# Half of the probability tiles of an attention turned by VectorE and moved through DRAM, with scores in 64-row matmuls

## What was changed

The tiles of a pair now alternate between the two heads. The first four (queries 0 to 255 of both heads) are turned by VectorE in 32x32 blocks into `blocks`, stored to a DRAM scratch `crossing` by one DMA and loaded into `moved` by four, which puts the blocks on the partitions they belong to. The last four are turned by TensorE, with one PSUM bank, and copied by ScalarE. The scores use the high and low parts unstacked, as three products per head, each of 64 rows: head 0 on partitions 0 to 63, head 1 on 64 to 127, alternating, into two banks. q and k parts are written by one full instruction each in place of halves. The product with v is issued at one step, in two halves of 256 queries, the moved one last. Some waits for weights are put at a later place.

```diff
-        q_st = sb("q_st", [P, 2, 2, S], F32R)
-        k_hi = sb("k_hi", [P, 2, 2, S], F32R)
-        k_lo = sb("k_lo", [P, 2, 2, S], F32R)
+        q_hi = sb("q_hi", [P, 2, S], F32R)
+        q_lo = sb("q_lo", [P, 2, S], F32R)
+        k_hi = sb("k_hi", [P, 2, S], F32R)
+        k_lo = sb("k_lo", [P, 2, S], F32R)
-        prob_t = sb("prob_t", [P, 2, 2, T, S])
+        prob_t = sb("prob_t", [P, 2, T, 2, 4, 2, Q])
+        blocks = sb("blocks", [P, 2, 4, T, 2, 2, Q])
+        moved = sb("moved", [P, 4, T, 2, 2, Q])
-        (psS0, psS1, psS2, psT0, psT1, psV, psA, psB) = bank
+        (psS0, psS1, psS2, psS3, psT, psV, psA, psB) = bank
...
+                def move_blocks(w):
+                    sp.wait_ge(s_blk, blk_count)
+                    sp.wait_ge(s_pv, pv_count)
+                    sp.dma_start(crossing.rearrange("a j b x -> (a j) b x"),
+                                 blocks[:, w % 2].rearrange("p b c h t i -> p b (c h t i)"))\
+                      .then_inc(s_out_blk, 16)
+                    sp.reg_add(blk_count, blk_count, 4)
+                    sp.reg_add(pv_count, pv_count, 1)
+                    sp.wait_ge(s_out_blk, out_count)
+                    for b in range(4):
+                        sp.dma_start(moved[b * Q:(b + 1) * Q].rearrange("p a c h t i -> p a (c h t i)"),
+                                     crossing[:, :, b, :].rearrange("a j x -> j a x")).then_inc(s_mov[b], 16)
...
                 def k_low(it, p):
-                    for i in range(4):
...
+                    pool.tensor_tensor(k_lo[:, p % 2, :], k_sum[:], k_hi[:, p % 2, :].bitcast(F32),
+                                       ALU.subtract).then_inc(s_klo, 1)
...
-                def k_double(it, p):
...
-                def copy_even(it, j):
...
+                def copy_turned(it, j):
+                    act.wait_ge(s_T, it * NB + w * 4 + j % 4 + 1)
+                    act.activation(prob_t[:, w % 2, :, h, :, t, :],
+                                   psT.rearrange("p (c a i) -> p c a i", c=T, a=4), ACT.Copy).then_inc(s_ca, 1)
...
-                def copy_odd(it, j):
...
+                def turn_blocks(it, j):
+                    w, t, h = j // 8, j % 4 // 2, j % 2
+                    dve.wait_ge(s_exp, it * NT + j + 1)
+                    if j % 8 == 0:
+                        dve.wait_ge(s_pv, it * HP + w + 1)
+                    dve.transpose(blocks[:, w % 2, :, :, h, t, :].rearrange("p b c i -> p c b i"),
+                                  prob[:, j % N_PROB, :].rearrange("p (c b i) -> p c b i", c=T, b=4))\
+                        .then_inc(s_blk, 1)
...
                 def scores(it, j):
-                    pe.matmul(psS[j % 3][:], q, k_hi[:, w % 2, a, :], start=True, stop=False)
-                    pe.matmul(psS[j % 3][:], q, k_lo[:, w % 2, a, :], start=False, stop=True)\
-                        .then_inc(s_S, 1)
+                    for i, (left, right) in enumerate(((q_hi, k_hi), (q_hi, k_lo), (q_lo, k_hi))):
+                        for a, r in enumerate(halves):
+                            mm = pe.matmul(psS[(j + a) % N_SC][:], left[r, w % 2, q], right[r, w % 2, :],
+                                           start=(i == 0), stop=(i == 2))
...
                 def transposes(it, j):
                     pe.wait_ge(s_exp, it * NT + j + 1)
-                    if j >= 2:
-                        pe.wait_ge((s_ca, s_cv)[j % 2], it * (NT // 2) + j // 2 + 1)
+                    pe.wait_ge(s_ca, it * NB + j // 8 * 4 + j % 4 + 1)
...
+                def prob_v(it, w):
...
+                    for g in (1, 0):
+                        if g == 0:
+                            for a in range(4):
+                                pe.wait_ge(s_mov[a], (it * HP + w) * 16 + 1)
+                        for n in range(T):
+                            for h, r in enumerate(halves):
+                                c = slice(p % 4 * P + h * DH, p % 4 * P + (h + 1) * DH)
+                                right = moved[:, :, n, h] if g == 0 else prob_t[:, p % 2, n, h]
+                                to = psV[r, g * 2 * P:(g + 1) * 2 * P]
+                                mm = pe.matmul(to.rearrange("p (t a i) -> p a t i", t=2, a=4),
+                                               v_tok[:, n, c], right, start=(n == 0), stop=(n == T - 1))
...
                         for j in range(NT):
-                            if j + AHEAD < NT:
-                                scores(it, j + AHEAD)
-                            transposes(it, j)
+                            if j % 2 == 0 and j + N_SC < NT:
+                                scores(it, j + N_SC)
+                            if s >= 4:
+                                transposes(it, j)
...
-                            if w >= 1 and s in (2, 4):
-                                for n in range(s - 2, s - 0):
-                                    prob_v(it, w, n)
+                            if w >= 1 and s == 3:
+                                prob_v(it, w)
```

More of the change, by code:

```diff
@@ L335, in transformer @@
         AHEAD = 3
+        N_SC = 4
+        Q = P // 4
+        NB = NT // 2
         x_hi = sb("x_hi", [P, S], F32R)
         x_lo = sb("x_lo", [P, S], F32R)
-        q_st = sb("q_st", [P, 2, 2, S], F32R)
+        q_hi = sb("q_hi", [P, 2, S], F32R)
+        q_lo = sb("q_lo", [P, 2, S], F32R)
         k_sum = sb("k_sum", [P, S])
-        k_hi = sb("k_hi", [P, 2, 2, S], F32R)
-        k_lo = sb("k_lo", [P, 2, 2, S], F32R)
+        k_hi = sb("k_hi", [P, 2, S], F32R)
+        k_lo = sb("k_lo", [P, 2, S], F32R)
         v_tok = sb("v_tok", [P, T, HP // 2 * P])
@@ L353, in transformer @@
         z_feat = sb("z_feat", [P, S])
-        landing = prob_t[:, 0].rearrange("p a c q -> p (a c q)")
-        qk_raw = landing[:, 0:2 * H * DH]
-        v_raw = landing[:, 2 * H * DH:3 * H * DH]
+        qk_raw = prob_t[:, 0].rearrange("p c h a t i -> p (c h a t i)")
+        v_raw = blocks[:, 0].rearrange("p b c h t i -> p (b c h t i)")[:, 0:H * DH]
+        w_raw = (qk_raw[:, 0:H * DH], qk_raw[:, H * DH:], v_raw)
         r_raw = kr_feat[:, HP - 2:, :].rearrange("p h s -> p (h s)")
         ff = attn[:, HP // 2:, :]
-        (psS0, psS1, psS2, psT0, psT1, psV, psA, psB) = bank
-        psS, psT = (psS0, psS1, psS2), (psT0, psT1)
-        bias_bank = (psS2, psT0)
+        (psS0, psS1, psS2, psS3, psT, psV, psA, psB) = bank
+        psS = (psS0, psS1, psS2, psS3)
+        bias_bank = (psS2, psT)
         halves = (slice(0, DH), slice(DH, P))
         v_at = {(4, 5): (4,), (4, 6): (5, 6), (4, 7): (7,)}
-        v_bank = (psT0, psT1, psA, psS2, psA, psB, psA, psA)
+        v_bank = (psS2, psS3, psT, psA, psA, psB, psA, psA)
         ff1_at = {(2, 6): (0, 1), (3, 5): (2,), (3, 6): (3,)}
@@ L378, in transformer @@
         s_q, s_qhi, s_qlo = sem("q"), sem("q_hi"), sem("q_lo")
-        s_k, s_ksum, s_khi, s_kdup, s_klo = sem("k"), sem("k_sum"), sem("k_hi"), sem("k_dup"), sem("k_lo")
+        s_k, s_ksum, s_khi, s_klo = sem("k"), sem("k_sum"), sem("k_hi"), sem("k_lo")
         s_v, s_vc = sem("v"), sem("vc")
         s_S, s_max, s_exp = sem("scores"), sem("max"), sem("exp")
-        s_T, s_ca, s_cv = sem("probT"), sem("copied_act"), sem("copied_dve")
+        s_T, s_ca, s_init = sem("probT"), sem("copied_act"), sem("zeroed")
+        s_out_blk, crossing = sem("blocks_out"), nc.dram_tensor("crossing", (4, Q, 4, 4 * P), F32,
+                                                                kind="Internal").ap()
+        s_blk, s_mov = sem("blocks"), [sem(f"moved{a}") for a in range(4)]
         s_pv, s_rec, s_wide, s_r, s_rc, s_attn = (sem("pv"), sem("rec"), sem("rec_wide"), sem("r"),
@@ L481, in _ @@
-                load_tail(L - 1)
-                sp.wait_ge(s_T, L * B * NT)
+                    if w == 0:
+                        sp.wait_ge(s_o, it + 1)
+                        load_o(sp, l)
+                    if w == 3:
+                        sp.wait_ge(s_f1c, (it + 1) * FB)
+                        load_f1(sp, l)
+                    if w == 5:
+                        sp.wait_ge(s_f2, it + 1)
+                        load_f2(sp, l)
+                    if w == 7:
+                        sp.wait_ge(s_hn, it + 1)
+                        load_rows(sp, l)
@@ new lines, in layer @@
+                def layer(l, last):
+                    for w in range(HP):
+                        move_blocks(w)
+                        load_tail(l, w)
+                    with sp.Fori(1, B - 1) as b:
+                        for w in range(HP):
+                            move_blocks(w)
+                    for w in range(HP):
+                        if w == HP - 1 and not last:
+                            sp.wait_ge(s_ksum, (l + 1) * B * HP)
+                            load_r(sp, l + 1)
+                        move_blocks(w)
+                    if not last:
+                        load_raw(sp, l + 1)
@@ new lines, in _ @@
```

(141 more changed lines are left out.)

46 lines of the change are left out of this document (9 added, 37 removed).

## What the kernel has to compute

```python
for i in range(L):                                   # L=4, B=4, S=512, H=16, DH=64, D=128
    q, k, val = split(h @ W_qkv[i])                  # each (B, S, H, DH)
    kr = (r @ W_r[i]).reshape(S, H, DH)
    AC = einsum('bqhd,bkhd->bhqk', q + u, k)
    BD = einsum('bqhd,khd->bhqk', q + v, kr)
    prob = softmax((AC + BD) / sqrt(DH), axis=-1)
    vec = einsum('bhqk,bkhd->bqhd', prob, val)
    h = layer_norm(h + vec @ W_o[i], ln1_g[i], ln1_b[i])
    h = layer_norm(relu(h @ W_ff1[i] + b_ff1[i]) @ W_ff2[i] + b_ff2[i], ln2_g[i], ln2_b[i])
```

## The kernel as it stood

| | |
|---|---|
| median of three runs | 2534.62 us (2531.99 to 2536.73) |
| profiled execution, its own time | 2527.1 us |
| span of the profile | 2525.2 us |
| PE busy | 2377.4 us (94%) |
| PEld busy | 1641.1 us (65%) |
| DVE busy | 1752.0 us (69%) |
| ACT busy | 1773.4 us (70%) |
| POOL busy | 930.2 us (37%) |
| DMA | 27.44 MB, mean 11 GB/s |
| granted TensorE clock | 0.975 |

### One profiled run, no edit

One profiled execution on the slowest core, in us unless ns is written; L12 is line 12 of the kernel. 1 busy time (PEld: TensorE's weight loads), 2 busy tenths in 40 slices (PEclk: granted clock), 3 DMA queues, 4 the chain that ended last, 5 costly groups with the idle time before them and its releaser, 6 DMA issues. The chain is left out here.

```text
span 2525.2 us, 45701 instructions
## 1 busy us (share of the span) xinstructions
PE 2377.4 (94%) x13516; PEld 1641.1 (65%) x13516; DVE 1752.0 (69%) x4418; ACT 1773.4 (70%) x3701; POOL 930.2 (37%) x806
## 2 busy tenths in 40 slices
PE   7999999998999999999999999989989999987998
PEld 3667666665666666665666666656666666656997
DVE  6768777676767676777767677767767776775124
ACT  5768777786867686877868686768768686844452
POOL 5434343433434344434334343425333443422000
PEclk8999999999999999999999999999999999998999
DMA  2000000001000000000000000000000000030000
GB/s 79 14 12 1 2 1 1 2 9 35 5 12 1 2 1 2 1 35 10 10 8 1 2 1 2 1 35 9 10 8 1 2 1 2 1 93 2 1 0 18
DMA packets 36409, 27.44 MB, mean 11 GB/s; under 512 B 10744, under 2 KB 32640, under 8 KB 35584
## 3 DMA queue, kind: packets, MB, share of 16 engines
q1 hardware_dynamic: 36096, 23.64, 3.4%
HBM read 22.59 MB, written 1.05 MB: 9 GB/s over the span
## 5 line engine op out<-in xcount | busy, mean ns | idle before, releaser
L738 DVE CUSTOM_DVE_ANT_0 prob<-bank,kr_bias 128x512 f32<-128x512 f32 x1024 | 693.7, 684 | 420.8 <-PE bank L922 413.8
L615 ACT ACTIVATE prob<-prob,neg_max 128x512 f32<-128x512 f32 x1024 | 738.1, 721 | 338.6 <-DVE neg_max L738 316.9
L526 POOL TENSOR_TENSOR k_lo<-k_sum,k_hi 64x512 fp32r<-64x512 f32 x512 | 654.7, 1279 | 533.4 <-DVE k_hi L731 503.3
L930 PE MATMUL bank<-ident,prob 128*128 128x128 f32 x4096 | 612.7, 273 | 20.8 <-DVE prob_t L745 18.9
L930 PEld LDWEIGHTS bank<-ident,prob 128*128 128x128 f32 x4096 | 499.5, 140 | 171.4 <-issue 28.7
L947 PE MATMUL bank<-prob_t,v_tok 128*64 128x512 f32 x2064 | 500.7, 609 | 0.8 <-DVE prob_t L745 0.8
L921 PE MATMUL bank<-k_hi,q_st 128*128 128x512 f32 x1024 | 481.2, 470 | 0.1
L922 PE MATMUL bank<-k_lo,q_st 128*128 128x512 f32 x1024 | 402.6, 393 | 0.0
L745 DVE COPY prob_t<-bank 128x512 f32<-128x512 f32 x512 | 351.2, 686 | 20.6 <-PE bank L930 20.6
L622 ACT ACTIVATE prob_t<-bank 128x512 f32<-128x512 f32 x512 | 300.1, 586 | 51.2 <-PE bank L930 48.4
L534 POOL COPY rec_wide<-rec 128x512 f32<-128x512 f32 x128 | 78.9, 616 | 631.7 <-DVE rec L751 631.7
(11 more groups left out here) (173 smaller groups left out, 2909.5 us busy)
## 6 DMA issues: line engine op xcount, KB each, us to landing
prob_t<-in_L_attn_W_qkv SPq DMA_DIRECT2D x4, 1024.0 KB, 4.9
o_w<-in_L_attn_W_o SPq DMA_DIRECT2D x5, 512.0 KB, 3.7
f_w<-in_L_attn_W_ff SPq DMA_DIRECT2D x10, 256.0 KB, 2.7
kr_feat<-in_L_attn_W_r SPq DMA_DIRECT2D x4, 512.0 KB, 3.2
prob_t<-in_L_attn_W_qkv SPq DMA_DIRECT2D x4, 512.0 KB, 5.9
kr_bias<-in_L_ffn_W SPq DMA_DIRECT2D x1, 2048.0 KB, 8.7
kr_bias<-in_L_ffn_W SPq DMA_DIRECT2D x4, 512.0 KB, 9.7
h_tok<-in_L_attn_x SPq DMA_DIRECT2D x4, 256.0 KB, 4.2
```

Of the source, the lines that this page charges most:

```text
L526: pool.tensor_tensor(k_lo[to, p % 2, a, :], k_sum[r, :], k_hi[r, p % 2, a, :].bitcast(F32), ALU.subtract)\
L615: act.activation(prob[:, j % N_PROB, :], prob[:, j % N_PROB, :], ACT.Exp, scale=-1.0, bias=neg_max[:, j % N_PROB:j % N_PROB + 1], accum_ou ...
L738: dve.tensor_tensor_reduce(prob[:, j % N_PROB, :], psS[j % 3][:], kr_bias[:, 2 * w + a, :], -SCALE, 3e38, ALU.add, ALU.min, neg_max[:, j % ...
L930: mm = pe.transpose(psT[j % 2][:, n * P:(n + 1) * P], prob[:, j % N_PROB, n * P:(n + 1) * P], ident[:])
```

## On the chip

The kernel now needs 1.3% more time.

The changed kernel takes 2566.23 us, median of four runs (2563.37 to 2567.82), against 2533.3 us for the kernel before (four runs). The ratio is 1.0128, 95% interval 1.0111 to 1.0146: slower by 1.3%.

What follows compares the result with a forecast made beforehand. The prediction took TensorE to bind, busy 125.09 of 130 us per batch row. Savings of 1.4 + 0.9 less costs of 1.4 + 0.3, taken as about 0.95 us over 128 pairs, gave 122 us, so 2412 us, range 2310 to 2560.

Steps and rivals of the forecast that it cites:

- the loop through DRAM: Per pair, 1 MB stored, 1 MB loaded, half the next product: 4.9 + 4.9 + 1.9 + 0.7 = 12.4 us, limiting projection-free pairs.
- the 64-row halves of the scores run side by side: Scores of a pair: 24 matmuls of 64 rows as 12 steps of 0.23 us, 2.8 us instead of 3.7, 0.9 saved.
- the change of array shape: TensorE switching between transposes and matmuls: about 0.18 us each, some eight per pair, 1.4 us lost.
- 1.4 + 0.9 - 1.4 - 0.3: TensorE per pair: four transposes fewer, scores saving, minus shape changes and transpose bank wait; said to leave 0.6 to 1.0 us.
- 0.95 us a pair: The saving applied to each of 128 pairs, 122 us in sum, giving 2412 us.
- The way to a slower kernel that it named: Score row halves do not overlap: 1.8 us more, with shape changes 2 us a pair, about 2760 us; slower had chance 0.25.
- VectorE and ScalarE had a fifth to spare: Over one batch row of 130 us, VectorE is busy 98.19 and ScalarE 98.77; the change takes more than it gives.
- The turned-tile bank: The single transpose bank waits for ScalarE's copy between tiles, adding perhaps 0.3 us a pair.
- 128 equal pairs: Whole kernel counted as 128 pairs saving about 0.95 us each, 122 us.

## Afterwards

### Why the prediction was wrong

The prediction was 2412 us, faster by 5%; the kernel takes 2566.23 us, slower by 1.3% and just outside the range (2310 to 2560).

**The main cause.** The change took 165.7 us of busy time from TensorE, and TensorE then stood idle 202 us more. Beside TensorE's own work two chains now pace the kernel, and each hides the other: VectorE's turned tiles, minima and q_lo (the low part of q) ahead of the next pair's scores, and the loop through DRAM (store, loads, half of the product with v, next store). Freeing either alone gives 46 us (the store and the loads left out: 2519.78 us) or 48 us (VectorE's transposes cut to a quarter: 2518.09 us), freeing both gives 154 us (2412.53 us). That this is the number forecast is chance, since that run leaves out work that the kernel needs. With only q_lo written one step earlier the wait of TensorE for it fell from 90.3 to 19.5 us and the kernel still took 2568.16 us, since the wait for the loaded blocks grew from 15.9 to 69.9 us; with the traffic out, the same edit took the kernel from 2519.78 to 2449.12 us.

**TensorE's work: right in direction, too small.** The prediction expected that the 64-row halves of the scores run side by side, that the change of array shape eats that gain, and that a pair saves 0.6 to 1.0 us. The halves do overlap: six matmuls take 0.89 us before the next instruction starts. Over 128 pairs the busy time fell by 1.3 us each, although the granted clock was at its lower level for 52 us more. The forecast's own terms (1.4 + 0.9 - 1.4 - 0.3) add up to 0.6 us a pair, 77 us and about 2458 us; it summed 0.95 us a pair, for which it gave no reason. It also charged eight changes of array shape to a pair, 1.4 us, of which the kernel before already had four (in the traces 1034 changes after, 538 before, over the kernel). The way to a slower kernel that it named, halves that do not overlap at 2760 us (2 us a pair make 2790), did not happen; the kernel is slower for another reason.

**The step that failed.** The prediction took TensorE's saving for the saving of the kernel, because VectorE and ScalarE had a fifth to spare on average (by its row a quarter, 98 us busy of 130). That is an average over a whole batch row. In the new order VectorE's turned tiles, four of the minima, k's two instructions and q_lo all fall in the first half of a pair, where TensorE has few transposes to fill the wait, and the scores of the next pair wait for q_lo. At the start of a batch row of the changed kernel the view of the timeline shows it, VectorE from one turned tile to q_lo and then TensorE:

```profile
1035.86 0.70 DVE L776 STREAM_TRANSPOSE blocks<-prob 128x512 f32<-128x512 f32 x1
...
1036.49 0.65 DVE L767 CUSTOM_DVE_ANT_0 prob<-bank,kr_bias 128x512 f32<-128x512 f32 x1
...
1037.07 0.71 DVE L776 STREAM_TRANSPOSE blocks<-prob 128x512 f32<-128x512 f32 x1
...
1037.70 0.65 DVE L767 CUSTOM_DVE_ANT_0 prob<-bank,kr_bias 128x512 f32<-128x512 f32 x1
...
1038.29 0.75 DVE L746 SCALAR_TENSOR_TENSOR q_lo<-bank,u_col,q_hi 128x512 fp32r<-128x512 f32 x1
...
1039.16 0.50 PE L956 MATMUL bank<-k_hi,q_hi 64*128 64x512 f32 x2 [2.41 <-DVE q_lo L746]
```

VectorE has no gap there, though it is busy only 61% of the span. Such waits come three times per batch row, 48 in all, 90.3 us. Leaving out a third of the score matmuls took 76 us off TensorE's busy time and 8 us off the kernel's (2558.17 us): a saving on TensorE is worth little in this order.

**The loop: foreseen, one term too small.** The prediction priced it as 4.9 us for the store, 4.9 for the loads, 1.9 for half a product and 0.7 for signals, 12.4 us. The store took 3.9. The four loads together took 6.9 us from the first issue to the last packet and another 0.9 until the product started, where the single 1 MB load of the kernel before had landed in 4.9. The loop is 13.7 us. The prediction set it beside the mean pair of 16.25 us, saw that it is near the pairs without a projection (about 13 us), and put no cost on it. From one store to the next the kernel now takes 13.7 to 14.4 us in four of the seven steps of a row, so the loop has next to nothing to spare there. It also binds more than its 15.9 us of shown waits say, because VectorE's chain hides it.

**The turned-tile bank: sized somewhat low.** The wait of the transposes for ScalarE's copy was put at 0.3 us a pair, 38 us; 71.7 us were measured, 18.9 of such waits having been there before, so 53 us more.

**The turn of a batch row: not priced.** The forecast counted 128 equal pairs. Measured between GpSimd's copies `rec_wide`, one per pair, the seven steps inside each of the 16 rows won 88 us, 0.8 us a step and within the 0.6 to 1.0 us forecast; the turns from one row to the next lost 106, and the stretches ahead of the first copy and behind the last one 18. A turn inside a layer takes 7.5 us more, 40.2 in place of 32.7 us. The q_lo wait of 2.4 us is one part: with q_lo written a step earlier the wait halved, and the turn came down by 2.7 us.

The branch at the end of TensorE's loop is another part: over the kernel its branches took 81.0 us against 68.8 before, and 68.0 with the traffic left out, so the traffic lengthens them by 13 us. The granted clock is a third part: behind the branch, and again behind the wait for q_lo, TensorE ran at the lower of its two levels, 9.7 us of a turn on average in place of 4.5, and was busy 31.8 us in place of 29.5. In the one turn of these twelve where that stretch was as short as in most turns before, with the same waits, the turn took 37.4 us in place of 39.7 to 41.0; with q_lo written earlier the stretch was 6.3 us and the busy time 29.6.

With the traffic out and the quarter transposes a turn still takes 35.3 us against 32.7. Of the last 2.7 us, 1.6 are waits that remain (q_lo 0.8, the row minimum 0.5, the turned-tile copy 0.25); the rest is open. The projections of v now run ahead of the product, in the stretch at the lower clock (matmuls 0.43 us apart in place of 0.23); no run put them back behind it, so what their place costs is not shown.

### What to carry to other kernels

A forecast per step of a loop also has to price the places where the loop turns over: here the steps won what was forecast, and the turns and the two ends lost more than that. When work moves from the busiest engine to others with slack on average, add up what each of them must do between two given waits of the busiest one, in issue order, and compare that with the stretch and not with the span. A new round trip through DRAM is a ring: price all its legs up to the point where it may start again, and set the sum beside the shortest period that the other savings are to reach. Where two rings are about equal, relieving one shows only part of its worth; an edit that cuts a large wait without moving the time is a reason to try it together with the other, not to drop it. Where the profile shows the granted clock drop behind a wait, the wait costs more than its own length.

### What the runs showed of the hardware

- Pairs of fp32r matmuls of 64 rows on different halves of the array, into different PSUM banks, ran side by side at 0.23 us a pair, the cost of one of 128 rows. The Trainium skill, "TensorEngine Tiling (Array Packing)", section Key Properties, says that tiles can load and multiply in parallel; the trace agrees. The same section of the Trainium skill says that changing the mode drains the engine; the trace fits this: in the changed kernel's timeline four transposes followed by such a pair take 0.57 us (1364.54 to 1365.11), against 0.35 us in the kernel before, where a full-width fp32r matmul follows (1363.60 to 1363.95).
- VectorE turned 128x512 fp32 in 32x32 blocks in 694 ns, as long as the copy of the same size out of PSUM that it replaced (686 ns).
- A store of 1 MB to DRAM, in the trace packets of 8 KB, landed in 3.9 us (median; 21 of 128 took over 5). Four loads of 256 KB each, in packets of 2 KB, issued 0.43 us apart, had their last packet after 6.9 us and landed after 7.7, although a single load of 1 MB had landed in 4.9 with the queues quiet. That same load took 8.7 us in the changed kernel.
- Traffic at 116 GB/s on average lengthened TensorE's branch at the end of a batch row: in eight of the twelve turns inside a layer it had taken 3.3 to 3.8 us and now takes 4.9 to 5.5, while the other four stayed near 5 us. Leaving the traffic out brought the eight back to 3.4 to 3.9 us, and the sum over the kernel to 68.0 us (68.8 before the change). The link to the traffic is shown, how it acts on the branch is not.
- TensorE's granted clock fell behind idle stretches, and that had a price: two turns of a row with the same instructions and waits took 40.2 us at a mean granted clock of 0.87 and 37.4 us at 0.95.
